# The query-key product of the attention messages formed by GpSimd, a step later, in two buffers

**Trace summary.** One profiled execution on the slowest core, in us unless ns is written; L12 is line 12 of the kernel. 1 busy time (PEld: TensorE's weight loads), 2 busy tenths in 40 slices (PEclk: granted clock), 3 DMA queues, 4 the chain that ended last, 5 costly groups with the idle time before them and its releaser, 6 DMA issues. The chain is left out here.

```text
span 2455.8 us, 51163 instructions
## 1 busy us (share of the span) xinstructions
PE 2066.8 (84%) x12429; PEld 1602.7 (65%) x12429; DVE 1930.8 (79%) x6246; ACT 1531.7 (62%) x4995; POOL 1477.2 (60%) x1755
## 2 busy tenths in 40 slices
PE   2998899888778749998777997567769999899995
PEld 2887777777656639996665996456646666555553
DVE  3656999999769977886775876587768888698885
ACT  0677667666669966775665886477734444355553
POOL 1777888888444545554785773222245666478886
PEclk9999999999889979998999998898879999899998
DMA  5666766666555544655786554344343333212221
GB/s 87 216 224 221 225 225 232 228 223 226 163 164 180 166 151 142 195 177 154 236 255 175 182 194 138 113 133 151 120 129 84 88 87 87 71 51 65 65 65 37
DMA packets 291547, 376.19 MB, mean 153 GB/s; under 512 B 59003, under 2 KB 142897, under 8 KB 291259
## 3 DMA queue, kind: packets, MB, share of 16 engines
q1 hardware_dynamic: 265658, 321.84, 41.5%
q0 software_dynamic: 25600, 51.09, 7.9%
HBM read 167.38 MB, written 206.80 MB: 152 GB/s over the span
## 5 line engine op out<-in xcount | busy, mean ns | idle before, releaser
L1956 DVE SCALAR_TENSOR_TENSOR phase_added<-phase_p_w,relation,phase_added 128x128 f32<-128x128 f32 x1200 | 344.6, 343 | 11.9 <-PE phase_p_w L1870 8.9
L1870 PE MATMUL phase_p_w<-w_rel,phase_rowsT 128*128 128x512 f32 (+1 forms) x600 | 260.3, 527 | 0.4 <-ACT phase_rowsT L1922 0.4
L382 PE MATMUL phase_p_h<-W2c,phase_g 128*128 128x128 f32 x1568 | 207.8, 289 | 59.0 <-ACT phase_g L335 45.0
L540 POOL TENSOR_TENSOR phase_o<-phase_y,phase_r 128x512 f32<-128x512 f32 x98 | 106.6, 1088 | 247.1 <-DVE phase_r L346 246.2
L382 PEld LDWEIGHTS phase_p_h<-W2c,phase_g 128*128 128x128 f32 x1568 | 197.0, 203 | 83.7 <-issue 81.3
L1870 PE MATMUL phase_p_w<-w_rel2c,phase_rowsT 128*128 128x512 f32 (+1 forms) x600 | 245.2, 527 | 0.4 <-ACT phase_rowsT L1922 0.4
L774 POOL DMA_INDIRECT phase_rows<-H,src_row x200 | 196.1, 980 | 57.8 <-issue 39.4
L774 POOL DMA_INDIRECT phase_rows<-X,src_row x200 | 191.0, 955 | 61.9 <-PE phase_p_T L1555 37.1
L320 ACT ACTIVATE phase_sq<-phase_y 128x512 f32<-128x512 f32 x294 | 181.6, 632 | 63.7 <-DVE phase_y L449 60.0
L389 PE MATMUL phase_p_g<-phase_x1T,W 128*128 128x512 f32 x392 | 203.0, 600 | 1.6 <-PEq L665 1.3
L341 DVE TENSOR_REDUCE phase_ss<-phase_sq 128x4 f32<-128x512 f32 x294 | 198.1, 674 | 1.9 <-PEq L909 0.7
(11 more groups left out here) (268 smaller groups left out, 6616.0 us busy)
## 6 DMA issues: line engine op xcount, KB each, us to landing
H<-phase_h SPq DMA_DIRECT2D x196, 256.0 KB, 4.3
X<-phase_x SPq DMA_DIRECT2D x196, 256.0 KB, 3.6
phase_same<-same_keys SPq DMA_DIRECT2D x175, 256.0 KB
phase_xT<-in_x_columns SPq DMA_DIRECT2D x98, 256.0 KB, 3.8
Z<-phase_x SPq DMA_DIRECT2D x98, 256.0 KB, 2.3
phase_x<-X SPq DMA_DIRECT2D x98, 256.0 KB, 3.6
out<-phase_o SPq DMA_DIRECT2D x98, 256.0 KB
H<-R SPq DMA_DIRECT2D x50, 256.0 KB, 2.5
```

Of the source, the lines that this page charges most:

```text
L382: last = self.nc.tensor.matmul(self.P["p_h2"][:, t, :], self.buf(f"g{k}", g)[:, t, :], self.W["W2c"][:, k, :], start=(k == 0), stop=(k == 1))
L1870: nc.tensor.matmul(p_w[(PARTS * (t % UNROLL) + n) % BANKS][:, 0:b - a, :], rowsT[v][:, :], w[:, a:b, :], start=True, stop=True).then_inc(s ...
L1956: nc.vector.scalar_tensor_tensor(out=added[v][r % 2][:, :], in0=p_w[(PARTS * (t % UNROLL) + n) % BANKS][:, r % RG, :], scalar=plane(D["rel ...
```

**Old kernel.**

- median of 3 runs: 2455.85 us (2450.74 to 2456.22)
- span of the profiled execution: 2455.8 us
- busy over the whole span: PE, DVE, ACT, POOL: 84%, 79%, 62%, 60%
- first and last gather of the attention stage start at: 211.6 and 615.5 us
- first and last query-key product start at: 238.7 and 634.8 us
- the product's duration, min / median / max: 279 / 1680 / 2468 ns

**Computes.**

```python
q = jnp.einsum('ni,hid->nhd', feat, Wq) + bq
k = jnp.einsum('ni,hid->nhd', feat, Wk) + bk
v = jnp.einsum('ni,hid->nhd', feat, Wv) + bv
scores = jnp.einsum('ehd,ehd->eh', k[src], q[dst]) / np.sqrt(D)
m = segment_max(scores, dst)
ex = jnp.exp(scores - m[dst])
attn = ex / segment_sum(ex, dst)[dst]
h = segment_sum(v[src] * attn[:, :, None], dst)
rst = h.reshape(N, H * D) + feat @ Ws + bs
```

**Patch.** GpSimd gets the product of tile k-8 into its stream, behind the two gathers of step k and ahead of its dense work; VectorE no longer forms it, and takes the sums by head of tile k-9. The product has two buffers. The stage has two steps more (T + 11 with T = 100), and takes two dense slots for each of them.

```diff
--- before.py
+++ after.py
@@ -777,13 +777,13 @@
 
 def attention_messages(nc, io, W, D, beside):
 
-    STEPS = T + 9
+    STEPS = T + 11
     places = beside.take(STEPS, 2 * STEPS)
     with Phase(nc) as m:
         xs, xd = ([m.sb(f"{n}{u}", [F, F]) for u in range(GATHERS)] for n in ("xs", "xd"))
         xT = [m.sb(f"xT{u}", [F, 2, 2, F]) for u in range(2)]
         qk = [m.sb(f"qk{u}", [F, 2, F]) for u in range(2)]
-        prod = m.sb("prod", [F, F])
+        prod = [m.sb(f"prod{u}", [F, F]) for u in range(2)]
         keys, same = ([m.sb(f"{n}{u}", [F, UNROLL, F]) for u in range(2)] for n in ("keys", "same"))
         p_xT = m.pb("p_xT", [F, 4, F])
         p_qkvy = [m.pb(f"p_qkvy{u}", [F, 4, F]) for u in range(2)]
@@ -815,6 +815,11 @@
                     if (t := at(k, 0)) is not None:
                         gather_tile(pool, io["x"], column(D["src_col"], t), xs, got_s, s["xT_transposed"], t)
                         gather_tile(pool, io["x"], column(D["dst_read"], t), xd, got_d, s["xT_transposed"], t)
+                    if (t := at(k, 8)) is not None:
+                        v = t % 2
+                        pool.wait_ge(s["qk_full"], t + 1)
+                        wait(pool, s["scores_full"], t - 1)
+                        pool.tensor_tensor(prod[v][:, :], qk[v][:, 0, :], qk[v][:, 1, :], ALU.mult).then_inc(s["prod_full"], 1)
                 over_all_tiles(step, places, lambda i: beside.dense.pool(pool, i))
 
             @block.tensor
@@ -857,11 +862,9 @@
                         nc.vector.tensor_tensor(qk[v][:, :, :], p_qkvy[v][:, 0:2, :], W["bqk"][:, :, :], ALU.add).then_inc(s["qk_full"], 1)
                         nc.vector.tensor_tensor(plane(D["R"], t, 0, F), p_qkvy[v][:, 2, :], W["bv"][:, :], ALU.add).then_inc(s["v_kept"], 1)
                         nc.vector.tensor_tensor(plane(D["Y"], t, 0, F), p_qkvy[v][:, 3, :], W["bsc"][:, :], ALU.add).then_inc(s["y_kept"], 1)
-                        dve.wait_ge(s["qk_full"], t + 1)
-                        wait(dve, s["scores_full"], t)
-                        nc.vector.tensor_tensor(prod[:, :], qk[v][:, 0, :], qk[v][:, 1, :], ALU.mult).then_inc(s["prod_full"], 1)
+                    if (t := at(k, 9)) is not None:
                         dve.wait_ge(s["prod_full"], t + 1)
-                        nc.vector.tensor_reduce(plane(D["scores"], t, 0, HEADS), prod[:, :].rearrange("p (h d) -> p h d", h=HEADS),
+                        nc.vector.tensor_reduce(plane(D["scores"], t, 0, HEADS), prod[t % 2][:, :].rearrange("p (h d) -> p h d", h=HEADS),
                                                 AX.X, ALU.add).then_inc(s["scores_full"], 1)
                     if (t := at(k, 2)) is not None and t % UNROLL == 0:
                         j = t // UNROLL
```

**Effect.** Run time went up by 2.0%.

| | before | after |
|---|---|---|
| median | 2456.03 us (2450.74 to 2459.36, 4 runs) | 2502.91 us (2501.58 to 2508.32, 4 runs) |
| span of the profiled execution | 2455.8 us | 2499.8 us |
| first and last gather of source rows start at | 211.6 and 614.3 us | 211.1 and 658.9 us |
| stretch between them | 402.7 us | 447.8 us |
| gathers of source rows that took over 1.15 us | 3 of 100 | 26 of 100 |

The kernel became slower: ratio 1.0197, 95% interval 1.0178 to 1.0216, 46.9 us between the medians. The two profiled executions lie 44.0 us apart, and all of that lies in the attention stage: from first to last gather the stage takes 45.1 us more, and two stages later the program still runs 45.0 us late.

What follows compares the result with a forecast made beforehand. The prediction took GpSimd to set the attention stage's pace, about 4.0 us per tile. It added one term, 45.6 us for the product on GpSimd, to 2455.85 us: about 2501 us, range 2482 to 2514.

Steps and rivals of the forecast that it cites:

- main term: Attention stage: the added product's own time lengthens a full GpSimd, 100 x 0.456 = 45.6 us.
- GpSimd sets the pace: Attention stage: GpSimd, busy 88.08 of 100 us and otherwise mostly in short idle before gathers, sets about 4.0 us per tile.
- Taking the product from VectorE wins nothing: Attention stage: VectorE's product, 101.6 of 250 us, is held up behind GpSimd and off the path; VectorE will idle instead.
- The product's own time, 100 x 0.456 = 45.6 us: Attention stage: one product per tile on GpSimd, priced at a 128x128 tensor_tensor's median of 456 ns, adds 45.6 us.
- It should bring no wait: GpSimd's product stands behind the gathers, its keys and queries ready a step earlier, so no waiting is added.
- The two further steps cost nothing: End of attention stage: two more steps bring four slots of dense work that later stages are spared; counted as nothing.
- The idle time ahead of the gathers, which might have taken the product in: Rival: GpSimd's idle, near 0.48 us per tile, takes in the product; time stays near 2455 us; within 0.3% given 7%.

**Why the prediction came out near, and which of its steps failed.**

The forecast of 2501 us, with a range of 2482 to 2514, lay 2 us from the measured 2502.91. The mechanism of its main term held, but the nearness owes something to chance: that term was 5 to 9 us too high, and a cost of 6 to 7 us had been left out.

- **GpSimd sets the pace: right.** The main cause of the slowdown is that the product was put on an engine whose instruction stream was already full in this stage: GpSimd was busy 88 of 100 us, and a fixed idle time ahead of its gathers, 0.46 us in each 4.0 us per tile, made up nearly all of the rest. With the multiplication cut to 8 of 128 columns, and all semaphores, lags and buffers kept, the time fell from 2502.91 to 2477.11 us; with the product formed a second time, for nobody, it rose to 2538.54 us.
- **Taking the product from VectorE wins nothing: right.** The kernel before with no product at all took 2457.43 us against 2455.17 us, though VectorE's busy time fell from 99 to 60 us in 100. Most of the 1.59 us that the product took at the mean was time in which it was held up: alone it took 0.28 us.
- **The product's own time, 100 x 0.456 = 45.6 us: too high.** The forecast was this one term on top of the time before. It was priced by the duration that the trace gives for an operation of the same shape. On a full engine the next instruction starts 0.41 us after the product, so it costs 41 us at most, and as only 91 of the products still have a gather behind them, 91 x 0.41 = 37 us in the stretch of gathers; a second, unused product per tile lengthened that stretch by 36.0 us. With the comparisons of destination keys cut short, the changed kernel took 2495.87 us against 2454.71 us before: 41.2 us for this term and the two further steps of the stage.
- **"It should bring no wait", so nothing is added but the product's own time: wrong for the stage.** The product itself hardly waits (1.0 us of idle time ahead of 55 products), but with its removal VectorE comes to another instruction at another time. The comparison of destination keys, which has both its inputs in SBUF as the product had, is now under way when a gather of source rows starts, 25 times where it was twice, and each time the gather takes about 1.26 instead of 0.98 us. Cutting the comparison to 8 of 128 columns took away 6 to 7 us. The same happened with the product left on VectorE and only formed a step later: 2464.41 us, and 2457.34 us with the short comparison, against 2455.17 and 2454.71 us of the kernel before.
- **The two further steps cost nothing: nearly right.** With the product left on VectorE a step later, and the short comparison, lag, buffers and steps together leave 2.6 us over the kernel before.
- **The idle time ahead of the gathers, which might have taken the product in: not so.** It is 0.46 us per tile before and after; the product filled none of it.

The sum as measured in the stretch of gathers: 37 us of products and 7.7 us by which the gathers of source rows got longer (105.4 against 97.7 us for all 100) make about 45 us, where 45.1 us were seen.

The mutual holding is told by the Trainium skill, "SBUF — State Buffer": by its section "Who interferes with whom", a VectorE instruction with two SBUF inputs contends with a GpSimd instruction that reads SBUF, and by its section "Summary: rules for kernel authors" the second of the two to issue is fully blocked until the first finishes. The traces agree that either can be held: a comparison that met a GpSimd tensor operation took 2.06 us instead of 0.68, and a gather that met a comparison 1.26 us instead of 0.98. On the order they agree only in part: the gather had started second, but the comparison of 2.06 us had, by its start in the profile, begun 0.22 us ahead of the tensor operation.

**What to carry to other kernels.**

An engine that shows 99% busy can still be a follower, if its instructions are held up while they run: look at the spread of one instruction's duration (279 to 2468 ns here), and take the engine whose busy time and fixed gaps together fill the stretch as the one that sets the pace. Work put on that engine is paid in full, at its spacing from start to start; here 0.41 us, where the duration said 0.47. And taking work off a follower shifts when its other instructions start, so look for those that the pacing engine's instructions hold up, or are held up by.

**What was not expected of the hardware.**

- The moment of arrival decides who pays. A comparison that starts 0.24 us after a gather of source rows began costs neither anything (0.68 and 0.96 us); one that starts 0.34 us ahead of the gather adds 0.28 us to it.
- It is not simply the first to start that goes on. In the kernel before, a product that began 0.47 us into a gather of destination rows, and 0.48 us ahead of the tensor operation behind it, needed 0.28 us by itself; yet it lasted 1.93 us, until that operation had ended. Whether the later part of the gather or the operation held it, no run here separates.
- VectorE's instruction can be held over a whole GpSimd tensor operation and then hold up GpSimd's next instruction, as in the kernel with the later product on VectorE: 2.06 us for a comparison of 0.68, and a gather of 1.23 us right behind.
- Whether the comparison can be moved to a place in VectorE's order where it meets no start of a gather was not tried.
